# SyncE fetches part of the rows of four gather passes one by one, and root rows move to an earlier phase

## What was changed

The last two batches of each gather pass (edges 105472 to 106249, 778 rows) are no longer fetched by GpSimd. SyncE fetches them during the pass: in each of 195 steps it reads four node numbers from SBUF into registers and issues four transfers of one row each, whose source and destination addresses come from registers, into buffers of their own (`side`). Its loop is unrolled over 32 steps. The consumers peel the last two batches off their loops and wait for all the rows. In the third node phase TensorE and VectorE also make the root rows x @ Wskip + bskip and keep them in `xT`; their dot products with the gate's weights are taken at the start of the attention pass. The last node phase is rewritten: it has no TensorE work, ScalarE scales the root rows by the gate, and the groups of tiles go through three stages one after the other instead of in sets of four. The hunks left out of the diff rename buffers, drop the bias split in three bf16 parts from the setup, and put the same calls into the other passes.

```diff
@@ -26,6 +26,11 @@
 NP = NT * P
 NB = -(-NT // BT)
 NSLOTS = 3
+SIDE = 2
+FIRST = BATCHES - SIDE
+SIDE_ROWS = 4
+SIDE_RING = P // SIDE_ROWS
+SIDE_STEPS = -(-(E - FIRST * BE) // SIDE_ROWS)
 COMBS = 7
 FAR = -3.0e38
 EPS = 1e-5
...
@@ -60,12 +65,12 @@
     eng.wait_ge(sems[k], 16 * dmas * r)
 
 
-def pipeline(eng, count, slots, stages, first=0):
+def pipeline(eng, count, slots, stages, first=0, tail=0):
 
 
     lag_max = max(lag for lag, _ in stages)
     head = -(-(lag_max + slots) // slots)
...
@@ -259,6 +258,8 @@
     def sync_first(self, sp):
         d, chunk = self.d, lambda a: a.rearrange("(p i) -> p i", p=P)
         sp.dma_start(self.g["src"][:, :], d["src"]).then_inc(self.s_src, 16)
+        sp.dma_start(self.g["side_src"].rearrange("k (r i) -> k r i", i=SIDE_ROWS),
+                     d["src_row"][FIRST * BE:EP].rearrange("(r k i) -> k r i", k=SIDE_RING, i=SIDE_ROWS)).then_inc(self.s_side_src, 16)
         for j in range(3):
             sp.dma_start(self.dst[j][:, :], chunk(d["dst"][j:j + EP])).then_inc(self.s_dst, 16)
         sp.dma_start(self.src[:, :], chunk(d["src_row"])).then_inc(self.s_dst, 16)
...
@@ -504,24 +492,64 @@
         link(v.tensor_copy(g["first"][:, :], a[:, :]))
 
 
-def edge_buffers(ph, width, depth=DEEP):
-    gath = [ph.sb(f"gath{k}", [P, BT, width]) for k in range(depth)]
-    return gath, ph.slot_sems("gath", depth), ph.sem("go")
-
-
-def gatherer(gp, g, table, gath, s_gath, s_go, s_free, s_copied=None):
-
-    depth = len(gath)
-    for n in range(BATCHES):
-        k, r = n % depth, n // depth
-        if s_copied:
-            stored(gp, s_copied, k, r)
-        room(gp, s_free, n, depth)
-        gp.sem_inc(s_go, 1)
-        for t in range(BT):
-            tile = n * BT + t
-            gp.indirect_dma_start(out=gath[k][:, t, :], out_offset=None, in_=table,
-                                  in_offset=bass.IndirectOffsetOnAxis(ap=g["src"][:, tile:tile + 1], axis=0)).then_inc(s_gath[k], 16)
+class Rows:
+
+
+
+
+    def __init__(self, nc, ph, g, table, width, depth=DEEP):
+        self.nc, self.src, self.table, self.depth = nc, g["side_src"], table, depth
+        self.ring = [ph.sb(f"gath{k}", [P, BT, width]) for k in range(depth)]
+        self.side = ph.sb("side", [P, SIDE * BT, width])
+        self.s_gath, self.s_go, self.s_blank = ph.slot_sems("gath", depth), ph.sem("go"), ph.sem("blank")
+        self.s_side = ph.slot_sems("side", SLOTS)
+
+    def at(self, n, k):
+        if isinstance(n, int) and n >= FIRST:
+            return self.side[:, (n - FIRST) * BT:(n - FIRST + 1) * BT, :]
+        return self.ring[k][:, :, :]
+
+    def landed(self, eng, n, k, r):
+        if isinstance(n, int) and n >= FIRST:
+            for j in range(SLOTS):
+                eng.wait_ge(self.s_side[j], 16 * SIDE_ROWS * len(range(j, SIDE_STEPS, SLOTS)))
+        else:
+            landed(eng, self.s_gath, k, r, BT)
+
+    def gather(self, gp, g, s_free, s_copied=None):
+
+        whole = (E - FIRST * BE) // P
+        gp.memset(self.side[:, whole:, :], 0.0).then_inc(self.s_blank, 1)
+        for n in range(FIRST):
+            k, r = n % self.depth, n // self.depth
+            if s_copied:
+                stored(gp, s_copied, k, r)
+            room(gp, s_free, n, self.depth)
+            gp.sem_inc(self.s_go, 1)
+            for t in range(BT):
+                tile = n * BT + t
+                gp.indirect_dma_start(out=self.ring[k][:, t, :], out_offset=None, in_=self.table,
+                                      in_offset=bass.IndirectOffsetOnAxis(ap=g["src"][:, tile:tile + 1], axis=0)).then_inc(self.s_gath[k], 16)
+
+    def fetch(self, sp):
+
+        sp.wait_ge(self.s_blank, 1)
+
+        def fetch(n, k, r):
+            if isinstance(n, int) and n >= SIDE_STEPS:
+                return
+            _, row = self.nc.values_load_multi_w_load_instructions(
+                self.src[k:k + 1, bass.ds(r * SIDE_ROWS, SIDE_ROWS)], engines=[mybir.EngineType.SP], min_val=0, max_val=N - 1,
+                skip_runtime_bounds_check_because="src holds numbers of nodes, as the reference's own indexing needs")
+            for i in range(SIDE_ROWS):
+                p = k * SIDE_ROWS + i
+                sp.dma_start(self.side[p:p + 1, bass.ds(r, 1), :], self.table[bass.ds(row[i], 1), :].unsqueeze(0)).then_inc(self.s_side[k % SLOTS], 16)
+        return fetch
+
+
+def on_ring(f, slots):
+
+    return lambda n, k, r: f(n, k % slots, r * (SIDE_RING // slots) + k // slots)
 
 
...
@@ -565,7 +593,8 @@
             beside.sync_before(sp)
             setup.sync_rows(sp)
             load, fill = mask_load(sp, g["same"], mask, s_mask, s_scan), beside.sync_stage(sp)
-            pipeline(sp, BATCHES, SLOTS, [(0, load), (0, fill)])
+            sp.wait_ge(setup.s_side_src, 16)
+            pipeline(sp, BATCHES, SIDE_RING, [(0, on_ring(load, SLOTS)), (0, on_ring(fill, SLOTS)), (0, rows_in.fetch(sp))])
             beside.all_filled(sp)
             setup.sync_last(sp)
...
@@ -596,7 +625,7 @@
                     for t in tiles_of(n):
                         m = pe.matmul(pX[0][:, cols(t - n * BT)], g["xT"][:, cols(t)], g["w"]["W0x"][:, :], start=True, stop=True)
                     m.then_inc(s_own, 1)
-                pipeline(pe, end, DEEP, [(0, turn), (2, ret)], first=first)
+                pipeline(pe, end, DEEP, [(0, turn), (2, ret)], first=first, tail=SIDE if end == BATCHES else 0)
...
@@ -822,12 +851,12 @@
             def load_seed(n, k, r):
                 room(sp, s_turns, n, SLOTS)
                 sp.dma_start(seed[k][:, :].rearrange("p (t f) -> p t f", t=BT), seeds[:, bass.ds(n * BT, BT), :]).then_inc(s_seed[k], 16)
-            pipeline(sp, BATCHES, SLOTS, [(0, load_seed), (0, mask_load(sp, g["same"], same, s_same, s_dest)),
-                                          (2, mask_load(sp, g["fresh"], fresh, s_fresh, s_max))])
+            pipeline(sp, BATCHES, SIDE_RING, [(0, on_ring(load_seed, SLOTS)), (0, on_ring(mask_load(sp, g["same"], same, s_same, s_dest), SLOTS)),
+                                              (2, on_ring(mask_load(sp, g["fresh"], fresh, s_fresh, s_max), SLOTS)), (0, rows_in.fetch(sp))])
 
         @block.gpsimd
         def _(gp):
...
@@ -964,11 +993,11 @@
                 for t in range(BT):
                     m = pe.transpose(pS[k % 2][H, cols(t)], seed[h][:, t * HID:(t + 1) * HID], g["ident"][:, :])
                 m.then_inc(s_turns, 1)
-                landed(pe, s_gath, k, r, BT)
+                rows_in.landed(pe, n, k, r)
                 room(pe, s_pre, n, 2)
                 pe.sem_inc(s_tgo, 1)
                 for t in range(BT):
-                    m = pe.transpose(pA[k % 2][H, cols(t)], gath[k][:, t, H], g["ident"][:, :])
+                    m = pe.transpose(pA[k % 2][H, cols(t)], rows_in.at(n, k)[:, t, H], g["ident"][:, :])
                 m.then_inc(s_turn, 1)
 
             def dot(n, k, r):
...
@@ -1168,7 +1198,8 @@
             def store_fix(q, k, r):
                 need(sp, s_fix, q)
                 sp.dma_start(g["run3"][bass.ds(q * GT + EP, GT), :], fix[k][:, :]).then_inc(s_fout[k], 16)
-            pipeline(sp, BATCHES, DEEP, [(0, on_short(load_pair)), (0, on_short(load_seed)), (0, on_groups(load_masks)), (12, on_groups(load_rims)), (19, on_groups(store_fix))])
+            pipeline(sp, BATCHES, SIDE_RING, [(0, on_ring(load_pair, SLOTS)), (0, on_ring(load_seed, SLOTS)), (0, on_ring(on_groups(load_masks), DEEP)),
+                                              (12, on_ring(on_groups(load_rims), DEEP)), (19, on_ring(on_groups(store_fix), DEEP)), (0, rows_in.fetch(sp))])
             for k in range(2):
                 sp.wait_ge(s_fout[k], 16 * GROUPS // 2)
 
...
@@ -1263,6 +1294,12 @@
             v.tensor_scalar(of_tile[:, :], of_tile[:, :], row[:, 1:2], None, ALU.is_equal).then_inc(s_const, 1)
             v.memset(state[0][:, :, :], 0.0)
             link(v.memset(state[1][:, :, :], 0.0))
+            root_rows, beta_w = g["xT"].rearrange("p (t f) -> p t f", f=D), g["wide"]["beta"]
+            link(v.tensor_tensor(w_skip[:, :], beta_w[:, D:2 * D], beta_w[:, 2 * D:3 * D], ALU.subtract))
+            for n in range(NB):
+                for t in tiles_of(n):
+                    ins = v.tensor_tensor_reduce(junk[:, t - n * BT, :], root_rows[:, t, :], w_skip[:, :], 1.0, 0.0, ALU.mult, ALU.add, g["skip_dot"][:, t:t + 1])
+                link(ins)
             v.wait_ge(s_lane, 16)
             v.tensor_copy(lane[:, :], lane_i[:, :]).then_inc(s_lane, 1)
             v.wait_ge(s_lane, 17)
...
@@ -1301,12 +1338,12 @@
 
             def weigh(n, k, r):
                 need(v, s_probe, r * rings + k // SLOTS)
-                landed(v, s_gath, k, r, BT)
+                rows_in.landed(v, n, k, r)
                 room(v, s_high, n, 2)
...
@@ -1588,9 +1625,14 @@
                     first = (t - j * per) * fw
                     m = pe.matmul(pT[j][:, first:first + fw], g["xT"][:, cols(n * BT + t)], follow[:, :], start=True, stop=True)
```

(165 more changed lines are left out.)

43 lines of the change are left out of this document (21 added, 22 removed).

## What the kernel has to compute

```python
edge_index = jnp.stack([src, dst])
x = _layernorm(x + _L0_gnn_ref(x, edge_index, L0_weight), axis=-1)              # mean of x[src], then a matmul
x = _layernorm(x + _L1_gnn_ref(x, edge_weight, src, dst, W1, ..., c2), axis=-1) # two-layer message, segment max
x = _layernorm(x + _L2_gnn_ref(x, edge_index, mlp_w1, ..., conv_b), axis=-1)    # gate per edge, weighted sum
x = _layernorm(x + _L3_gnn_ref(x, edge_index, Wq, ..., Wbeta), axis=-1)         # attention, 4 heads of 32

# the end of _L3_gnn_ref
    msg = v[src] * alpha[:, :, None]
    out = jax.ops.segment_sum(msg, dst, num_segments=n)
    out = out.reshape(n, HC)
    x_r = x @ Wskip + bskip
    beta = jax.nn.sigmoid(jnp.concatenate([out, x_r, out - x_r], axis=-1) @ Wbeta)
    return beta * x_r + (1.0 - beta) * out
```

## Where the time went without the edit

| what | before |
|---|---|
| median of 3 runs | 5323.26 us (5323.25 to 5325.54) |
| the profiled execution's own time | 5324.11 us |
| span of its trace | 5322.4 us |
| GpSimd busy | 3945.2 us (74%) |
| VectorE busy | 3510.2 us (66%) |
| TensorE busy | 3488.8 us (66%) |
| ScalarE busy | 1537.8 us (29%) |
| granted TensorE clock, mean | 0.675 of full speed |

### One profiled run, no edit

How to read it: one execution, slowest core, us unless ns; L and a number is a source line. 1 busy time by engine, 2 the same in 40 slices (tenths; PEclk the granted TensorE clock), 3 DMA queues, 4 the chain that set the end, 5 groups by cost and what they waited for, 6 DMA issues and landing times. The chain is left out here.

```text
span 5322.4 us, 85536 instructions
## 1 busy us (share of the span) xinstructions
PE 3488.8 (66%) x19081; PEld 2667.4 (50%) x19081; DVE 3510.2 (66%) x6976; ACT 1537.8 (29%) x3619; POOL 3945.2 (74%) x4526
## 2 busy tenths in 40 slices
PE   4444443356666666558888888766653788888873
PEld 3333333244444444336666666555642566666662
DVE  6555322227888888756777777788874566666667
ACT  1111111142222222242222222277763222222222
POOL 7777777677777777677777777588877777777763
PEclk7555555578888888875555555588886677777775
DMA  8555555536676766636666666589984677676661
GB/s 236 181 185 184 183 186 186 163 92 197 206 211 206 211 207 210 178 98 170 170 172 169 172 171 169 136 279 288 294 259 132 208 216 216 212 217 214 212 184 50
DMA packets 804058, 1015.33 MB, mean 191 GB/s; under 512 B 230872, under 2 KB 509411, under 8 KB 803942
## 3 DMA queue, kind: packets, MB, share of 16 engines
q1 hardware_dynamic: 454164, 466.36, 29.0%
q0 software_dynamic: 144320, 323.10, 23.2%
q10 hardware_dynamic: 205458, 224.65, 12.1%
HBM read 652.07 MB, written 361.61 MB: 190 GB/s over the span
## 5 line engine op out<-in xcount | busy, mean ns | idle before, releaser
L523 POOL DMA_INDIRECT L_gath<-tab,src x832 | 794.0, 954 | 256.4 <-issue 251.4
L523 POOL DMA_INDIRECT L_gath<-in_x,src x832 | 786.4, 945 | 258.9 <-issue 251.7
L523 POOL DMA_INDIRECT L2a_gath<-tab_h,src x832 | 788.4, 948 | 253.7 <-issue 253.7
L523 POOL DMA_INDIRECT L_gath<-tab_kv,src x832 | 787.7, 947 | 253.5 <-issue 240.1
L658 ACT ACTIVATE L_back<-L_pB 128x512 f32<-128x512 f32 x624 | 364.7, 585 | 898.1 <-PE L_pB L629 888.0
L641 DVE TENSOR_TENSOR_SCAN L_acc<-L_mask,L_acc,L_pT 128x512 f32<-128x512 bf16 x207 | 264.8, 1279 | 532.9 <-PE L_pT L587 532.0
L587 PE MATMUL L_pT<-ident,L_gath 128*128 128x128 f32 x832 | 223.3, 422 | 528.9 <-DMA L_gath<-in_x,src 524.1
L629 PE MATMUL L_pB<-ident,L_acc 128*128 128x128 f32 x2496 | 517.9, 347 | 1.0 <-DVE L_acc L888 0.5
L718 POOL TENSOR_SCALAR L_hoth<-L_row,L_high,ew_sb 128x49 f32<-128x49 bf16 x832 | 443.7, 566 | 67.8 <-DVE L_part L760 65.9
L629 PEld LDWEIGHTS L_pB<-ident,L_acc 128*128 128x128 f32 x2496 | 407.4, 184 | 156.6 <-issue 153.2
L587 PEld LDWEIGHTS L_pT<-ident,L_gath 128*128 128x128 f32 x832 | 145.0, 212 | 604.6 <-DMA L_gath<-in_x,src 500.8
(11 more groups left out here) (287 smaller groups left out, 7610.5 us busy)
## 6 DMA issues: line engine op xcount, KB each, us to landing
run<-L_back ACTq DMA_DIRECT2D x416, 256.0 KB, 3.6
L_seed<-seed SPq DMA_DIRECT2D x416, 256.0 KB
run<-L_back ACTq DMA_DIRECT2D x208, 264.0 KB, 2.7
seed<-L_zeros SPq DMA_DIRECT2D x208, 256.0 KB
sent<-L2a_gath ACTq DMA_DIRECT2D x208, 256.0 KB, 2.8
L_sent<-sent SPq DMA_DIRECT2D x208, 256.0 KB, 4.9
run<-L_back SPq DMA_DIRECT2D x208, 256.0 KB, 4.8
L_mask<-same SPq DMA_DIRECT2D x208, 128.0 KB, 3.2
```

The costliest lines, as they stand in the source:

```text
L523: gp.indirect_dma_start(out=gath[k][:, t, :], out_offset=None, in_=table, in_offset=bass.IndirectOffsetOnAxis(ap=g["src"][:, tile:tile + 1 ...
```

## Timing with the edit

Slower: a run takes 0.72% more time than it did.

| | before | after |
|---|---|---|
| median | 5323.26 us (5318.78 to 5329.33, 8 runs) | 5361.64 us (5356.61 to 5369.89, 8 runs) |
| ratio | | 1.0072, 95% interval 1.0061 to 1.0083 |
| profiled execution: its own time, span | 5324.11 us, 5322.4 us | 5365.48 us, 5363.8 us |

A forecast was written before the change was run, and what follows sets the result against it. GpSimd's issue of indirect transfers was taken to bound the gather passes. About 12 us gained over the four passes and 17 us in the last node phase gave 5323 - 12 - 17 = 5294 us; predicted 5295 us, range 5278 to 5335.

The forecast's parts named there:

- whether the row transfers fit on SyncE: Gather passes: SyncE's issues take 3.7 us of 5.0 per batch, leaving 1.3 us for register reads; taken to fit, narrowly.
- The price of a row: SyncE in the gather passes: issues with register addresses stand 0.52 us apart, so four rows cost 2.1 us.
- The other loads: SyncE in the gather passes: three issues per batch besides the row transfers, 1.6 us.
- The read: SyncE in the gather passes: reading four numbers into registers, unpriced, taken to fit in the 1.3 us left.
- The rival: Register reads over 1.3 us a step make SyncE pace two passes: 195 us, near 5490 us; chance of slower 0.21.
- GpSimd bound the passes: Four gather passes: GpSimd issues 832 indirect transfers, one per 1.25 us; eight fewer land the last gather 10 us earlier.
- the term of 8 us: End of each gather pass: two batches still computed at about 4 us each, so a pass gains only 2 to 4 us.
- The third node phase and the dot products: Additions and matmuls hide behind GpSimd's 98 transfers; 18 us of dot products hide behind the last pass's first loads; no cost.
- The last node phase: Loses about 30 us of VectorE time, but ScalarE becomes the bound at about 7 us per group; gain some 17 us.

## Looking back

### Why the prediction was wrong

**The outcome and its cause.** The prediction said 5295 us, faster by half a per cent; the kernel took 5361.6 us, 0.7% slower. The main cause is that in the attention pass SyncE's program costs 5.76 us per batch in its loop, more than the 5.01 us of GpSimd's four gathers, and so paces the pass: the stage grew from 1078.7 to 1166.5 us. With the fetch undone in that pass alone the kernel took 5272.4 us, and with it kept but SyncE's loop written out 5267.9 us. The 128 steps of the loop take 737 us where GpSimd needs 641, 96 us too much, and the gathers ended 91 us later than eight fewer would have.

**The step that failed: whether the row transfers fit on SyncE.** The prediction summed three issues per batch at 0.52 us and four rows at the same price, 3.7 us, left 1.3 us for reading the four numbers, and took that to fit in the 5.0 us of a batch. The price of a row was the term that broke it, and the other loads were too small as well. Without any read the work of a step still came to 5.12 us, not 3.7.

- The price of a row. The 0.52 us were the spacing of issues whose source alone comes from a register. The row transfers in the loop have a register for the destination in SBUF too, and stand 0.75 us apart: 529 ns in the instruction, 93 ns of arithmetic ahead of it, and the gaps. In the written-out steps of the same trace the instruction takes 248 ns. With a constant source and the register left on the destination it took 506 ns. Four rows cost 3.0 us, not 2.1.
- The other loads. Three per batch is the second pass's number. In the attention pass SyncE issues, per four batches, four pairs, four seeds, two masks, two rims and one store: 13, with waits on semaphores before the rims, and the masks take 0.58 us each in place of 0.33. Together they cost 2.0 us per batch, not 1.6.
- The loop itself. It had no term. After each of its three branches back SyncE stood still for 3.3 to 3.5 us, 10 us of the 96. The Trainium skill, "Runtime: NRT & Kernel Launch", section "Instruction fetch mechanics", warns that a taken branch can stall the fetch of instructions and that this is a reason to unroll. The trace agrees as far as the pause goes, 3.3 to 3.5 us with 32 steps in the loop's body against 0.2 us in the same pass of the kernel before, with 8; that the fetch of instructions causes it is not shown by a run.
- The read. It had no row, only a bound of 1.3 us, and it kept to it: by the whole loops with and without it, four numbers take 0.64 us. The register load itself is 473 ns long. The Trainium skill, "Runtime: NRT & Kernel Launch", section "Instruction fetch mechanics", states about 200 ns per register for loads from HBM. Here, from SBUF, it was less, 473 ns for four or 0.12 us each.

Together, each instruction counted from the end of the one before it, over the 128 steps: rows 3.03, read 0.65, other loads 2.0, branches 0.09, sum about 5.76 us per batch.

**The rival.** The prediction named one: if reading the registers takes over 1.3 us a step, SyncE paces the passes, and 0.5 us too much in 195 steps of two passes is 195 us, near 5490 us. SyncE did pace a pass, but not for that reason: the read took half of its bound, and the rows and the other loads were what was too dear. It happened in one pass, in the 128 steps of the loop only, at 0.75 us each. The weakness that the prediction saw, a narrow fit with one term unpriced, was real; the term it doubted was not the one that failed.

**What was right, and where by luck.**

- GpSimd bound the passes, and fewer gathers help where SyncE keeps up. The prediction took 10 us off the gathers of each pass and gave some 8 back for two batches computed at its end. The gathers of the first three passes did take 8 to 11 us less. The time from the last gather to the next phase's first fetch grew from 13.6 to 15.0 us in the first pass, which gained 9.9 us, but from 18.9 to 27.7 us in the second, which gained nothing. There the term of 8 us held. Over the first three passes the gain was 15.4 us by the traces, where 2 to 4 us each would make 6 to 12. It came as 9.9, -0.8 and 6.3 us, so it is in part luck that the sum lies near. Undoing the fetch in these three, with the attention pass undone too, cost 5288.2 - 5272.4 = 16 us. With the loop written out the attention stage took 1073.7 us, 5 us less than before.
- The second pass had little room. SyncE's loop there took 667.6 us for 128 steps, 5.22 us per batch, and it hardly waited in it; its gathers still took 8 us less, so the lead that SyncE had was enough there.
- The third node phase and the dot products cost nothing: 138.2 us against 138.4, and an attention stage of 1078.9 us against 1078.7 with all gathers on GpSimd.
- The last node phase. Its new bound, ScalarE, was named rightly, the size not: a group takes it 6.03 us, not about 7; twelve full groups, the small last one and the 12.6 us before the first fill the 91.0 us of the phase. The phase became shorter by 31.6 us, not 17. The kernel with the node phases' part alone took 5288.2 us beside 5322.3, 34 us less. This larger gain hid a part of the loss.

**What was ruled out.** The 778 small transfers do no harm to the rest. With a constant source row they all ran from the loop, in as many packets, and the kernel took 5273.1 us. With SyncE's loop written out they all ran in the attention pass and the kernel took 5267.9 us. Their bytes play no part either: with the rows cut from 1024 to 64 bytes and the loop kept it took 5362.6 us.

**What stays open.** Why one issue costs 0.26 to 0.28 us more with a register for its destination. In every such issue of these runs the row also goes in 16 pieces, and with a constant destination in one; the two were not separated. A rim's transfer in the same loop has 16 elements too and takes about 0.32 us, so the number of pieces alone does not make 0.5 us. Whether the second pass would gain from a written-out loop was not tried. Why one register load takes 473 ns in the attention pass and 312 ns in the second is not known.

### What to carry to other kernels

Before work is moved to an idle engine's queue, add up all that this queue does in the stage with the highest load, in the form in which it will be issued there, and over the whole loop rather than a few steps of it; an engine that the page shows with no busy time can still be the one that paces a pass. Price a transfer by its addresses: here an issue took twice as long once the destination in SBUF came from a register, and writing the steps out turned a kernel 0.7% slower into one 1% faster. Look for the point in time where the rate changes (here GpSimd's gathers per 50 us fell from about 4450 us on, 35 us after SyncE had entered its loop): it names the cause sooner than totals do.

### What the runs showed of the hardware

- On SyncE an issue of a one-row transfer took 248 ns with a constant destination and the source in a register, 506 ns with the destination in a register and a constant source, and 529 ns with both, whether the row had 64 or 1024 bytes. With the destination in a register the row went in 16 pieces, with a constant destination in one.
- Reading four numbers from SBUF into SyncE's registers took one instruction of 473 ns (312 ns in the second pass), and 0.64 us of a step in all.
- A branch back to the start of SyncE's 32-step loop was followed by 3.3 to 3.5 us without an instruction in the attention pass, and by 0.2 us in the kernel before, with 8 steps.
- In the last node phase a table load of ScalarE took 1283 ns, as before, and the next activation began at once after it. The 24 loads in place of six did not keep the phase from falling from 122.6 to 91.0 us, while VectorE's busy time in it fell from 98.0 to 71.5 us.
